# Convolutional outlook attention on one core: when the probabilities are loaded, and where the combine's four parts stand in the period

## The edit

The loads of the probabilities move to the end of the sync queue's step and one unit further ahead: step t now loads those of t+2, behind the store of t+2 and the loads of x, and waits for the logits of t+3 instead of for the store. The logits on TensorE wait in their turn until the probabilities of the unit before are stored. The four combine parts, and the four evacuations on VectorE, stand together at the head of the period. For the last unit the loads wait for the stores and the combines directly.

```diff
@@ -275,9 +275,13 @@
                 sp.dma_start(dst, tl[:, k]).then_inc(s_as, 16)
 
             def load_probs(t):
-
-                k = ring(t, 2)
-                wait(sp, s_as, lin(t, 16, 16))
+                k = ring(t, 2)
+                if isinstance(t, int) and t == NT - 1:
+                    wait(sp, s_as, 16 * NT)
+                    wait(sp, s_c, 4 * (t - 1))
+                else:
+
+                    wait(sp, s_l, lin(t, 1, 2))
                 for n in range(GT + 1):
                     lo, hi = max(0, 2 * n - 2), min(GR, 2 * n + 1)
                     at = ring(t, 3) * SCR + n * NA + (lo - (2 * n - 2)) * PF
@@ -304,12 +308,12 @@
             def step(t):
                 if present(t + 1):
                     move_v(sp, t + 1, 0, NG // 2)
-                if present(t + 1):
-                    load_probs(t + 1)
                 if present(t + 2):
                     store_probs(t + 2)
                 if present(t + 5) and not (isinstance(t, int) and t + 5 < 2):
                     load_x(t + 5)
+                if present(t + 2):
+                    load_probs(t + 2)
 
             run(sp, step)
 
@@ -445,6 +449,7 @@
                 k = ring(t, 2)
                 wait(pe, s_pu, lin(t, 1, 1))
                 wait(pe, s_sm, lin(t, SM, 1 - SM))
+                wait(pe, s_as, lin(t, 16))
                 for n in range(2):
                     for a in range(2):
                         last = nc.tensor.matmul(psl[:, n, 0:NA // 2], pooled[:, k, a],
@@ -494,22 +499,19 @@
                 here, ahead = present(t), present(t + 2)
                 if here:
                     combine(t, 0)
+                    combine(t, 1)
+                    combine(t, 2)
+                    combine(t, 3)
                 if ahead:
                     v_group(t + 2, 0)
                 if present(t + 4):
                     transpose_slab(t + 4)
-                if here:
-                    combine(t, 1)
                 if present(t + -1):
                     project(t + -1, 0)
                 if ahead:
                     v_group(t + 2, 1)
-                if here:
-                    combine(t, 2)
                 if present(t + 3):
                     logits(t + 3)
-                if here:
-                    combine(t, 3)
                 if ahead:
                     v_group(t + 2, 2)
                 if present(t + -1):
@@ -730,18 +732,15 @@
                 here, behind = present(t), present(t + -1)
                 if here:
                     y_out(t, 0)
+                    y_out(t, 1)
+                    y_out(t, 2)
+                    y_out(t, 3)
                 if present(t + 3):
                     x_lo(t + 3)
-                if here:
-                    y_out(t, 1)
                 if behind:
                     res_add(t + -1, 0)
-                if here:
-                    y_out(t, 2)
                 if present(t + 3):
                     softmax_in(t + 3)
-                if here:
-                    y_out(t, 3)
                 if behind:
                     res_add(t + -1, 1)
                 if present(t + 3):
```

## What the kernel has to compute

```python
pooled = xb.reshape(B, C, h, s, w, s).mean(axis=(3, 5))          # 2x2 mean
a = jnp.transpose(pooled, (0, 2, 3, 1)).reshape(B, h * w, C)
a = a @ attn_w.T + attn_b                                        # 648 logits per window
a = a.reshape(B, h * w, heads, kk, kk).transpose(0, 2, 1, 3, 4) * scale
a = jax.nn.softmax(a, axis=-1)
...
v = jnp.einsum('blpi,poi->blpo', v, Wp)                          # a 256x256 matrix for each of 9 places
v = v.reshape(B, h * w, kk, heads, hd).transpose(0, 3, 1, 2, 4)
o = jnp.einsum('bnlpq,bnlqd->bnlpd', a, v)                       # the combine
...
y = _fold(o, (H, W), k, pad, s)                                  # windows overlap and are summed
y = y @ proj_w.T + proj_b
...
x = x + _L0_conv_ref(_gn(x), ...)
```

## The kernel as it stood

| | |
|---|---|
| time, median of 3 runs (range) | 5069.82 us (5066.87 to 5079.14) |
| profiled execution, its time and its span | 5096.31 us, 5094.5 us |
| TensorE matmul / weight load busy | 4476.4 us (88%) / 3590.9 us (70%) |
| VectorE / ScalarE / GpSimd busy | 3567.5 us (70%) / 1570.7 us (31%) / 2187.8 us (43%) |
| mean granted TensorE clock | 0.996 |
| chain that ended last: TensorE / sync queue / DMA | 59% / 21% / 10% |

### Profiler output for the unedited kernel

The page is one execution under the profiler, slowest core; times in us unless marked ns, Lnnn a source line. Parts: engine busy times, 40 slices in busy tenths (PEclk is TensorE's granted clock), DMA queues, the critical chain, the costliest instruction groups (busy, mean ns, idle before and its releaser), DMA issues.

```text
span 5094.5 us, 150314 instructions
## 1 busy us (share of the span) xinstructions
PE 4476.4 (88%) x56848; PEld 3590.9 (70%) x56848; DVE 3567.5 (70%) x6996; ACT 1570.7 (31%) x3334; POOL 2187.8 (43%) x1807
## 2 busy tenths in 40 slices
PE   0003999999999999999999999999999999999998
PEld 0002777777777777777777777777777777777776
DVE  7887666666666766666766767667667666776774
ACT  0001333333333333333333333333333333333332
POOL 0002444444444444444444544444444444444443
PEclk9999999999999999999999999999999999999999
DMA  9784777787778877777778877778778777877785
GB/s 360 308 351 161 224 224 226 226 229 228 226 221 228 230 223 221 228 219 228 228 226 230 232 225 226 227 224 229 223 218 229 223 230 228 231 229 225 225 228 166
DMA packets 1000694, 1179.74 MB, mean 232 GB/s; under 512 B 416580, under 2 KB 863944, under 8 KB 995784
## 3 DMA queue, kind: packets, MB, share of 16 engines
q1 hardware_dynamic: 715400, 607.59, 39.8%
q0 software_dynamic: 110656, 402.70, 24.3%
q10 hardware_dynamic: 174080, 160.50, 13.8%
HBM read 627.02 MB, written 220.18 MB: 166 GB/s over the span
## 4 chain that ended last, share of the span: by engine, by line
PE 59%; SPq 21%; DMA 10%; issue 5%; DVE 4%; ACT 1%; DVEq 0%; POOL 0%; ACTq 0%
PE psv L424 23%; PE psc L466 15%; PE psp L477 12%; SPq L286 11%; SPq L231 10%; PE psl L450 8%; DMA agvg<-scr_probs 6%; DMA agvg<-in_x 4%; DVE res L616 2%; ACT vtok L567 1%; PE psx L486 1%; DVE slab L616 1%; DVE slab L623 1%; DVE agvg L652 0%; DVEq L616 0%
## 5 line engine op out<-in xcount | busy, mean ns | idle before, releaser
L466 PE MATMUL psc<-agvg 126*32 126x78 f32 x40960 | 1204.0, 251 | 122.9 <-DMA agvg<-scr_probs 83.9
L466 PEld LDWEIGHTS psc<-agvg 126*32 126x32 f32 x40960 | 962.3, 112 | 416.5 <-issue 375.4
L367 POOL TENSOR_TENSOR res<-res,pb 128x1024 f32<-128x1024 f32 (+1 forms) x256 | 640.4, 2502 | 1331.7 <-DVE res L725 1315.8
L424 PE MATMUL psv<-wvh,xl 128*128 128x256 f32 (+1 forms) x3072 | 1189.9, 387 | 7.9 <-ACT vtok L561 5.6
L424 PE MATMUL psv<-wvl,xh 128*128 128x256 f32 (+1 forms) x3072 | 1038.9, 338 | 18.1 <-issue 18.1
L424 PE MATMUL psv<-wvh,xh 128*128 128x256 f32 (+1 forms) x3072 | 1037.1, 338 | 0.0
L477 PE MATMUL psp<-wp,y 128*128 128x256 f32 x4096 | 996.7, 386 | 2.1 <-DVE res L725 2.1
L565 ACT ACTIVATE vtok<-psv,vscale 128x256 f32<-128x256 f32 x768 | 363.8, 474 | 1692.1 <-PE psv L424 1692.1
L477 PEld LDWEIGHTS psp<-wp,y 128*128 128x128 f32 x4096 | 757.9, 190 | 148.6 <-issue 45.0
L561 ACT ACTIVATE vtok<-psv,vscale 128x256 f32<-128x256 f32 x768 | 338.8, 475 | 1325.6 <-issue 1083.0
L424 PEld LDWEIGHTS psv<-wvh,xl 128*128 128x128 f32 x3072 | 579.5, 189 | 152.3 <-issue 87.2
(11 more groups left out here) (70 smaller groups left out, 3973.8 us busy)
## 6 DMA issues: line engine op xcount, KB each, us to landing
agvg<-in_x SPq DMA_DIRECT2D x32, 4096.0 KB, 12.7
slab<-in_x POOLq DMA_DIRECT2D x256, 512.0 KB, 5.6
xraw<-in_x SPq DMA_DIRECT2D x512, 256.0 KB
res<-in_x POOLq DMA_DIRECT2D x254, 512.0 KB, 7.1
out_y<-res POOLq DMA_DIRECT2D x254, 512.0 KB
agvg<-vtok ACTq DMA_DIRECT2D x1024, 126.0 KB
agvg<-vtok SPq DMA_DIRECT2D x1024, 126.0 KB
scr_probs<-tl SPq DMA_DIRECT2D x256, 324.0 KB, 3.4
```

The lines of the kernel that those rows point to most:

```text
L367: nc.gpsimd.tensor_tensor(tile, tile, pb[:].unsqueeze(1).unsqueeze(1).broadcast_to([P, 2, n, C]), ALU.add).then_inc(s_rb, 1)
L424: last = nc.tensor.matmul(psv[:, bank, at * C:(at + n) * C], x_part[:, k, 2 * a + row, first:first + P], w_part[:, a, ki, kj].rearrange("p ...
L466: last = nc.tensor.matmul(psc[part, s % 2, n // 4, 3 * GR * (g - g0):3 * GR * (g - g0 + 1)], vg[0:KP, k, g, n * HD:(n + 1) * HD], probs[:, n],
```

## On the chip

Run time went up by 30.3%.

The changed kernel takes 6616.34 us (median of 4 runs, 6612.20 to 6629.95) against 5074.48 us before: a ratio of 1.3034, interval 1.2986 to 1.3081, 1542 us more. It is slower, as forecast, but by more than four times the 350 us that were forecast.

A forecast was written before the change was run, and what follows sets the result against it. TensorE was taken as the bound, transfers hard behind; the added wait closes a loop of 8.50, 0.97, 6.07 and 3.4 us, 18.94 against 17.56 a unit, 353 us over 256 units: 5420 us predicted, range 5220 to 5580.

The forecast's parts named there:

- this loop: Sync queue and TensorE: logits wait for the store, behind the move, behind the period before; 18.94 us against 17.56 a unit.
- the block of four combine parts at the head: TensorE at the period's head: its third part waits 0.74 us for the first part's evacuation, taken as hidden in the loop.
- the loads of the probabilities leave the path: Ahead of the combine on TensorE: issuing these loads early saves at most 122.9 us of idle time.
- the sum of the loop: One period of the changed kernel: 18.94 us, 1.38 more than 17.56, or 353 us over 256 units.
- the store, from issue to landing: Sync queue's store of the probabilities: lands 3.4 us after its issue, as in the kernel before.
- from the logits' start to the period's head (the next combine): On TensorE: 9.40 us in the kernel before, less 0.90 for a combine block that moves away, so 8.50 us.
- from the head to the store's issue: Period's head to the sync queue's store: 0.97 us to the move, then 6.07 us for its five issues.
- The way to the other side: Sync queue's move: much shorter issues let the store land in time, saving 122.9 us, about 4950 us; 0.07 for faster.

## Afterwards

### Why the direction was right and the size wrong

**The cause.** The changed kernel took 6616.34 us against 5074.48. The main cause is one added wait: TensorE's logits of a unit wait until the probabilities of the unit before are stored, and the sync queue issues that store behind its share of the move of v (the DMAs that bring the v products to where the combine reads them), which itself can start only when TensorE's period is over. So store, logits, the rest of the period and the move follow one another in a closed loop, 24.28 us in one period of its trace and 23.84 us a unit on average, where a unit took 17.91 us before. 1028.5 us of idle time stand ahead of the logits, where there was none. With this wait alone taken from TensorE and put on the sync queue, ahead of the loads that need the store, the kernel took 5129.76 us: the wait is worth 1487 of 1542 us. With the wait kept and the store issued ahead of the move it took 5167.48 us, which shows that the loop passes through that order on the queue.

**What the prediction had right.** It named this loop, with these links and in this order. It held that the block of four combine parts at the head would cost little, because its wait is hidden in the loop: the early loads with the wait but without the block took 6724.62 us, 108 us more than with it, and the block alone, in the kernel before, cost 81 us (5158.95 us). It held that the loads of the probabilities leave the path: the idle time that they cost ahead of the combine (83.9 us) is gone, and it didn't matter.

**The step that failed** is the sum of the loop, 18.94 us, of which two terms were read from the kernel before at places where the new loop doesn't put them:

| term of the loop | predicted | measured in one period |
|---|---|---|
| the store, from issue to landing | 3.40 us | 6.87 us |
| from the logits' start to the period's head (the next combine) | 8.50 us | 10.03 us (4.14 + 1.38 + 1.73 + 2.78) |
| from the head to the store's issue | 7.04 us | 7.34 us |
| sum (the last 0.04 us are issue) | 18.94 us | 24.28 us |

- *The store's landing.* 3.4 us was the median of a store issued after 14 small loads; behind the move it took a median of 6.5 us. That is 3.1 us a unit, some 790 us, and the largest error. Within it the store's own issue on the queue is about 0.8 us longer, a median of 1.20 us against 0.36. With the store issued ahead of the move, and so earlier in the period, it landed after a median of 4.7 us: a part of the 3.1 us goes with its place, and why it lands later stays open beyond that.
- *The logits.* Their 2.38 us were a duration at full clock. The prediction itself forecast that TensorE would wait ahead of them, but left out what a wait does to the matmuls after it: in that period, after 3.0 us of idleness, the granted clock over the logits was 0.59, and they took 4.14 us. Filling about 3 us of each gap with useless matmuls brought the kernel from 6616.34 to 6206.30 us, so the slow clock is worth about 410 us (1.6 us a unit), and it lies inside the loop.

Take both off the 23.84 us that a unit took on average: 23.84 - 3.1 - 1.6 = 19.1, close to the 18.94 of the forecast. The mechanism was right, and the two mis-sized terms account for what the sum missed.

**The way to the other side**, that the move's issues get much shorter once the loads no longer press behind them, did not happen: they took 6.07 us before and 6.33 us after, in one period each.

**Why the queue's wait is cheap.** The store lands as late, after 6.3 us, in the kernel with the wait on the sync queue. But there it stands in another round: the move, the landing of the store and the loads follow one another on the queue, 5.92 + 6.44 + 5.59 = 17.95 us from one move to the next in one period of its trace, about the 17.91 us of a unit before. The 10.03 us of TensorE from the logits to the period's head run beside this round and are not in it. The queue has hardly any slack left, so a longer landing would cost there too; no run tries that.

### What to carry to other kernels

When a change adds a wait, follow the awaited thing back until it meets the waiting engine again: if it does so within one period, the sum of the links is a floor for the period, whatever the engine's busy share. Take each link's duration for the place that it will have (behind which transfers, after how much idleness), not from the median of its old place. Two cures brought this kernel within 2% of the one before: the wait that only orders a transfer behind another, put on the queue that issues it (5129.76 us), and the transfer that an engine waits for, issued ahead of the bulk transfers on its queue (5167.48 us). Add up the queue's own round as well.

### What the runs showed of the hardware

- **TensorE's clock.** In one period of the changed kernel the granted clock was 0.59 over the 4.1 us after a gap of 3.0 us, between the two levels of 1.2 and 2.4 GHz, and 1.00 over the 5.8 us after that; a mean gap of 1.0 us ahead of the logits (262.6 us over 256 units, with the useless matmuls) left the mean at 0.997. Useless work in a gap made the kernel 6% faster. The Trainium skill, page TensorE: Matmul & The Clock Gate, section "HAM oscillation — how this bites in real kernels", tells of the same trap in a loop that waits for DMAs; this trace agrees, with 678 ns for a logits matmul against 437 in the kernel with the wait on the sync queue, without the gap.
- **The landing of a store.** One store of 324 KB landed after 3.4 us behind the small loads (3.4 also with the block alone) and after 6.3 to 6.8 us in the four kernels beside the changed one that issue it behind the move. Issued ahead of the move, and so earlier in the period, it landed after a median of 4.7 us, by the semaphore updates in that trace. So a part of the difference goes with its place; whether the move's bytes ahead of it on the queue do that, or the loads of x, slab and residual in flight (0.99 of the DMA engines busy while TensorE waited), no run separates. The Trainium skill, page DMA: Bandwidth & Descriptors, section "Queues, rings and completion order", says that each DMA engine consumes the descriptors of a ring in order; that would fit the first, and no run here shows that order itself.
- **VectorE beside GpSimd.** With the evacuations grouped, `x_lo` on VectorE runs while GpSimd works on its own tiles, and takes a mean of 3.3 us where it took 1.2; VectorE's busy time rose by 548 us without setting the time. In the changed kernel the 27 of 256 with no tensor instruction of GpSimd beside them took a mean of 1.22 us, the other 229 of 3.56 us.

One `x_lo` (DVE L668) of the changed kernel, and the GpSimd instructions beside it, in the timeline:

```profile
3023.10 4.68 DVE L668 TENSOR_TENSOR xl<-xraw,xh 128x1024 fp32r<-128x1024 f32 x1
...
3023.49 1.98 POOL L338 TENSOR_TENSOR xraw<-xraw,gmean 128x1024 f32<-128x1024 f32 x1
...
3025.42 1.28 POOL L349 TENSOR_TENSOR slab<-slab 128x512 f32<-128x512 f32 x1
...
3026.77 1.60 POOL L351 TENSOR_TENSOR slab<-slab 128x256 f32<-128x256 f32 x1
```
